# Graph attention and a mixture of experts on one core: rolled loops, a nop before each block maximum, and a later place for one block

### What does this kernel compute?

```python
# attention, per head; x is (3327, 256), adj is 0/1 with ones on the diagonal
keys, queries, values = n @ Wk[h], n @ Wq[h], n @ Wv[h]      # n = layernorm(x)
atts = queries @ keys.T / key_dim ** 0.5
atts = atts - 1e16 * (1.0 - adj)
atts = softmax(atts, axis=-1)
x = x + sum over h of (atts @ values) @ Wo[h]
# experts; xf = layernorm(x)
gate = softmax(relu(xf @ gw1 + gb1) @ gw2 + gb2)
top_w, top_idx = top_k(gate, 2);  top_w = softmax(top_w)
x = x + sum over chosen e of top_w * (gelu(xf @ we1[e] + be1[e]) @ we2[e] + be2[e])
```

### What does the change do?

Three things. In `project` and `mix` several Python loops, which wrote their bodies out, become hardware loops (`Fori`) on their engines; the loops of `attend` stay as they are. In `attend` VectorE gets a `nop` between the wait for a ring block and the instruction that takes its maximum, 1,456 times in all. On TensorE the one block of group 6 comes after all four score tiles of its group and no longer after the second.

```diff
@@ by_twos (TensorE in project; TensorE and SyncE in mix)
-    for two in range(CHUNKS // 2):
+    with eng.Fori(0, CHUNKS // 2) as two:
         for i in range(2):
             body(two * 2 + i, i)
@@ Normalise.moments_of (VectorE)
-            for c in range(first, end):
+            with v.Fori(first, end) as c:
@@ over_ahead (VectorE and ScalarE, in project and mix)
-    for two in range(TURNS):
+    with eng.Fori(0, TURNS) as two:
@@ project, SyncE
-            for two in range(TURNS):
+            with sp.Fori(0, TURNS) as two:
@@ attend, block_max (VectorE)
                 v.wait_ge(ring_full, n * RING + b + 1)
+                v.nop(nofuse=True)
                 r = ring[:, b % 2, 0:cols]
                 v.tensor_tensor_reduce(r, r, masks[parity][:, 0, bass.ds(tile * N + kb * MAXCOLS, cols)], 1.0, -3e38,
@@ attend, TensorE, in the loop over groups
                         for i in range(GROUPS[(g + 1) % NG]) if scored else ():
                             score(scored[0], scored[1], scored[2], scored[3], (g + 1) % NG, i)
-                            if g == 6 and i == 1:
-                                max_blocks()
+                        if g == 6:
+                            max_blocks()
                         for i in range(GROUPS[g - 1]):
                             weigh(s, u, h, g - 1, i)
@@ mix, over_tiles (TensorE and ScalarE)
-            for c in range(CHUNKS - 1):
+            with engine.Fori(0, CHUNKS - 1) as c:
@@ mix, SyncE (loads of att)
-            for c in range(1, CHUNKS):
+            with sp.Fori(1, CHUNKS) as c:
@@ mix, VectorE (att_low, add_projection)
-            for c in range(CHUNKS - 1):
+            with v.Fori(0, CHUNKS - 1) as c:
```

### What does the profiler show before the change?

How to read it: one execution, slowest core, us unless ns; L and a number is a source line. 1 busy time by engine, 2 the same in 40 slices (tenths; PEclk the granted TensorE clock), 3 DMA queues, 4 the chain that set the end, 5 groups by cost and what they waited for, 6 DMA issues and landing times. The chain is left out here.

```text
span 2393.1 us, 61600 instructions
## 1 busy us (share of the span) xinstructions
PE 2128.3 (89%) x23837; PEld 1726.8 (72%) x23838; DVE 1971.0 (82%) x4548; ACT 1767.0 (74%) x2572; POOL 554.0 (23%) x510
## 2 busy tenths in 40 slices
PE   3959999999999999999999999999999956517993
PEld 2637788888888888888888888888888845416883
DVE  4638999999999999999999999999999938673444
ACT  2447888888888888888888888888888743403541
POOL 3001212111111112111111112111111129205772
PEclk9979999999999999999999999999999978558997
DMA  5772233332333233332333233332332145505666
GB/s 144 178 202 69 79 89 87 92 90 74 98 82 94 80 89 87 93 90 74 98 82 94 80 89 87 93 91 74 98 82 49 33 160 177 129 0 109 152 149 210
DMA packets 190104, 240.99 MB, mean 101 GB/s; under 512 B 78752, under 2 KB 146080, under 8 KB 189600
## 3 DMA queue, kind: packets, MB, share of 16 engines
q1 hardware_dynamic: 177488, 207.87, 32.8%
q0 software_dynamic: 8832, 26.22, 3.7%
q10 hardware_dynamic: 3536, 3.41, 0.4%
HBM read 141.09 MB, written 29.49 MB: 71 GB/s over the span
## 5 line engine op out<-in xcount | busy, mean ns | idle before, releaser
L562 DVE TENSOR_TENSOR prob_hl<-prob,prob_hl 128x768 f16<-128x768 f32 (+1 forms) x728 | 751.5, 1032 | 40.7 <-ACT prob_hl L650 40.6
L648 ACT ACTIVATE prob<-scores 128x768 f32<-128x768 f32 (+1 forms) x832 | 727.0, 874 | 61.9 <-PE scores L721 54.6
L719 PE MATMUL scores<-Q,K 128*128 128x256 f16 x2704 | 738.1, 273 | 0.2 <-ACT prob_hl L650 0.2
L720 PE MATMUL scores<-Q,K 128*128 128x256 f16 x2704 | 737.9, 273 | 0.0
L650 ACT ACTIVATE prob_hl<-scores 128x768 f16<-128x768 f32 (+1 forms) x832 | 730.7, 878 | 0.0
L735 PE MATMUL outp<-V,prob_hl 128*128 128x129 f16 x5408 | 586.1, 222 | 2.6 <-DVE prob_hl L562 2.1
L737 PE MATMUL outp<-V,prob_hl 128*128 128x65 f16 x5408 | 564.1, 194 | 0.0
L549 DVE CUSTOM_DVE_ANT_0 ring<-ring,mask 128x512 f32<-128x512 f32 (+1 forms) x784 | 499.0, 673 | 56.9 <-PE ring L698 52.1
L698 PE MATMUL ring<-K,Q 128*128 128x512 f16 (+1 forms) x1456 | 504.8, 371 | 40.3 <-ACTq L665 24.9
L735 PEld LDWEIGHTS outp<-V,prob_hl 128*128 128x128 f16 x5408 | 490.6, 97 | 21.8 <-DVE prob_hl L562 3.4
L737 PEld LDWEIGHTS outp<-V,prob_hl 128*128 128x128 f16 x5408 | 483.3, 98 | 8.3
(11 more groups left out here) (181 smaller groups left out, 1950.6 us busy)
## 6 DMA issues: line engine op xcount, KB each, us to landing
K<-K SPq DMA_DIRECT2D x104, 416.0 KB, 4.0
stage<-in_adj SPq DMA_DIRECT2D x97, 416.0 KB, 3.3
stage<-in_adj_t SPq DMA_DIRECT2D x97, 416.0 KB, 4.2
stage<-in_we POOLq DMA_DIRECT2D x16, 512.0 KB, 5.2
q_dram<-qk SPq DMA_DIRECT2D x52, 128.0 KB, 2.5
K<-qk SPq DMA_DIRECT2D x52, 128.0 KB, 2.5
Q<-q_dram SPq DMA_DIRECT2D x104, 64.0 KB, 3.4
att_dram<-att SPq DMA_DIRECT2D x52, 128.0 KB, 2.2
```

Of the source, the lines that this page charges most:

```text
L562: v.tensor_tensor(prob_hl[:, g % 2, LO, 0:cols], prob[:, g % 2, 0:cols], prob_hl[:, g % 2, HI, 0:cols], ALU.subtract).then_inc(lo_done, 1)
L648: a.activation(prob[:, g % 2, 0:cols], scores[:, g % 2, 0:cols], ACT.Exp)
L719: pe.matmul(o, K[:, h, t * P:(t + 1) * P], Q[:, parity, h, :], start=True, stop=False)
L720: pe.matmul(o, K2[:, u, t * P:(t + 1) * P], Q2[:, u, :], start=False, stop=False)
```

### How long did it take before?

| what | value |
|---|---|
| median of 3 runs | 2,394.96 us (2,393.96 to 2,396.21) |
| profiled execution: its own time / its span | 2,394.96 us / 2,393.1 us |
| busy over the span: PE, DVE, ACT, POOL | 2,128.3, 1,971.0, 1,767.0, 554.0 us |
| 200 to 1,950 us (attention), busy: PE, DVE, ACT | 1,723.78, 1,621.45, 1,536.91 of 1,750 us |
| 60 to 120 us (projection), busy: PE, DVE, ACT | 56.42, 37.46, 29.06 of 60 us |
| 2,060 to 2,120 us (layer norm, gate), busy: PE, DVE, ACT | 24.59, 36.89, 21.31 of 60 us |
| granted TensorE clock, mean | 0.95 of full speed |

### What did the forecast say?

Attention, with TensorE and VectorE tied, was taken to bound the kernel. 2,395 + 28 (later block) + 14 (nop) + 5 (loops) = 2,442 us; predicted 2,440 us, range 2,402 to 2,500 us.

### What happened to the run time?

The kernel now needs 1.6% more time.

The kernel takes 2,433.22 us (median of 4 runs) against 2,394.94 us (median of 4): 38.3 us more, ratio 1.0163, 95% interval 1.0145 to 1.0180. The profiled execution took 2,433.68 us, with a span of 2,431.9 us.

The account below looks back on a forecast made before the run.

Parts of the forecast that it names:

- the nop's 14 us: Nop before all 1,456 block maxima in attention: 10 to 30 ns each, 15 to 40 us less slack, taken as 14 us.
- the later block's term: Moving group 6's block behind two more score tiles in attention: about 0.3 us over 102 steps, about 28 us.
- That attention decides, and that its two main engines are tied: Attention, some 1,750 of 2,393 us, sets the time; TensorE and VectorE wait for each other in its 104 head steps.
- at its start as the prediction says: In attention, TensorE waits for VectorE at the start of a block pair: 127.2 us over 384 waits.
- The step grows once VectorE's 0.62 + 0.32 us of standing still are used up: In an attention step, longer VectorE work lengthens the step only after its 0.94 us of standing still are used up.
- The block starts 0.66 us later: Group 6's block in attention follows two more TensorE score tiles, so VectorE starts it 0.66 us later.
- 0.32 us of it is absorbed and 0.3 us stays: In attention, VectorE's wait behind the moved block takes up 0.32 us of its delay; about 0.3 us per step remains.
- The loops cost about 5 us: Hardware loops in the stages around attention add some 5 us; a full queue pays nothing for a loop.
- register work in chains of short waits: Reason given for the loops' 5 us: register work in the short-wait chains of projection, layer norm and gate.

### Why was the prediction right in its direction and size, and which steps missed?

The whole change cost 38.3 us (2,394.9 to 2,433.2 us); forecast were 45 to 47 us slower, with 2,402 to 2,500 us as range. That the total came so near is in part luck: the nop's 14 us came for another reason than the one given, and the later block's term was rounded down towards what it cost.

**The main cause** is the later place of block 0 on TensorE, a little over half of the cost, and the nop in front of that same block on VectorE, some 10 us more. Alone, the later place took 2,414.5 us against 2,394.0 us, +20.5 us. With the nop added at this one block, 104 nops of 1,456, it was +30.6 us. In the whole change the attention stage grew by 33.5 us and the outer stages by 5 us.

**That attention decides, and that its two main engines are tied: right.** A head step is a ring: VectorE takes the maxima from block 0 to block 10; the end of block 10 frees the ring half that TensorE waits for; from there TensorE runs without a wait of note to block 0 of the next round, for which VectorE stands still. Before the change another branch ended last in front of the low half of group 6: TensorE's transposes of the row maxima, ScalarE's two copies of them (from 1009.56 us, after 0.69 us of waiting for the transposes), its exponentials of group 6, which stand behind these copies in its queue, and at 1011.56 us VectorE's low half. Block 0 sat beside it with 0.45 us to spare. TensorE being busy for 1,723.78 of 1,750 us told nothing of this; the waits between the block maximum on VectorE and the block's matmul on TensorE, 127.2 us in one direction and 56.8 us in the other, did. The 127.2 us are waits of weight loads, and most of them pass under matmuls that by the profile still run (the matmuls themselves were idle for this reason for 3.1 us); they stand in front of the second block of a pair, and not at its start as the prediction says (1018.09 us for the first, 1018.48 us for the second after 0.29 us of waiting). The Trainium skill, "Perfetto Trace Analysis", section "Identifying the Most-Contended Engine", warns that matmul busy time says little of how close TensorE is to its limit; the trace agrees, since all these waits lie in a stage in which TensorE reads as 98.5% busy.

**The step grows once VectorE's 0.62 + 0.32 us of standing still are used up: wrong.** They were never used up. With the later block alone VectorE stood still for 1.27 us in front of block 0, more than both waits together before (0.94 us), and the step grew all the same. The wait in front of the block is set by TensorE and took up nothing of the delay; what counts is the room between block 0 and the low half behind it.

**The block starts 0.66 us later: right.** It measured 0.65 us (from 1.58 to 2.23 us behind the start of the low half of group 5).

**0.32 us of it is absorbed and 0.3 us stays: the mechanism was right, the size off.** 28 us were forecast, 20.5 us came. The prediction's own numbers do not give its 28 us: 0.66 - 0.32 = 0.34 us, over 102 steps 35 us. So by its own numbers the term was 1.7 times what it cost, and the rounding hid half of that. The profile counts the idle time of 0.32 us from the end of the accumulator's read. But the low half need not wait for that end: with the later block it starts in the same instant as the read, 0.62 us after the block began, while before it began 1.07 us after. So the room was 0.45 us, and 0.65 - 0.45 = 0.20 us a step is what is left (16.79 to 16.98 us), times 104 about 20 us. With the block placed after three score tiles, 0.33 us later, the kernel took 2,395.0 us, +1.1 us with an interval that holds zero: a delay within the room costs nothing that shows.

**The nop costs 10 to 30 ns each at 1,456 places, 14 us: about the right sum for a wrong reason.** Its place decides and not its number. Alone it cost 2.4 us and left the regular step at 16.79 us. Where the block is there already, rows follow one another as before. Where VectorE stands waiting, it starts 0.10 us later, 0.63 in place of 0.53 us after TensorE's weight load. Before, the room behind block 0 swallowed that; with the later block the room is used up, and every step pays: 17.09 us in place of 16.98 us. With the nop at that block only, the step was 17.09 us; with it at the other 1,352 blocks and not there, 16.98 us, and the time 25.2 us above the kernel before. So the two edits cost more together than the sum of each alone (attention +33.5 us against 19.3 us for the later block and 2.4 us for the nop), and the forecast added them as if each had its own price. The rows that the prediction gives for its 10 to 30 ns do not show the overlap of under 0.1 us that it takes from them (elsewhere in the trace it is 0.08 us), and an overlap is not the price of a nop. In the trace of the kernel after, the rows of the nop's line are these, with shortest, median and longest time in ns; first all of them, then the one at block 0 of the step shown above, and between them TensorE's weight load for this block:

```profile
L548 DVEq EVENT_SEMAPHORE  x1456: 21/21/16051, 161.1 to 1954.0; - x182
...
1030.46 0.10 PEld L699 LDWEIGHTS ring<-K,Q 128*128 128x128 f16 x1
...
L548 DVEq EVENT_SEMAPHORE  x1: 21/21/21, 1031.0 to 1031.0; - x1
```

The nop stands on VectorE's queue (DVEq) and takes 21 ns in the median. At block 0 it stands at 1031.0 us, 0.5 us behind the weight load, which is where the maximum itself began without it, and the maximum begins at 1031.09 us. So the nop now ends the wait, and the maximum follows some 0.1 us behind it. The Trainium skill, "PSUM — Partial Sum Buffer", section "Engine vs sequencer instructions", says that a nop is run by the sequencer and not by the datapath; the trace agrees, as the 1,456 nops stand on the queue and the engine's own rows stayed at 4,548. What fills the 0.10 us, of which the nop's row is only 21 ns, no run shows.

**The loops cost about 5 us: right in size, the reason open.** Alone they cost 5.8 us. Nearly all of it is in projection: attention begins at 159.3 us and not at 153.7 us, and ScalarE waits 28.8 us for stores of K in place of 9.2 us, while its waits for TensorE fell from 35.4 to 20.7 us. In the whole change projection grew by 3.4 us and the stage up to the end of the sorting by 1.6 us; with the loops alone that second stage did not grow (210.0 us against 210.4 us), so the 1.6 us are not shown to be theirs. The reason given (register work in chains of short waits) was not shown either: the row that grew is a wait for a DMA.

**The sum.** By times: later block 20.5, nop at block 0 some 10, nop at the others some 5 (3 of them in the steps that change chunks: 0.15 + 0.11 us in each of 12 chunks), loops 5.8: 41 us against 38.3 us measured. The 5 us are the difference of two runs whose intervals overlap (1.0074 to 1.0108 and 1.0089 to 1.0123). Projection alone varied from kernel to kernel (152.2 to 154.1 us without the loops, 157.1 and 159.3 us with them), so the attention stage by itself is the cleaner measure, from one profiled execution of each kernel. From its 1,795.6 us it grew by 19.3 us with the later block alone, by 31.2 us with the nop at block 0 as well, by 24.0 us with the nop at all other blocks instead, by 2.4 us with all the nops alone, and by 33.5 us in the whole change. So of these 33.5 us the later block is 19.3, the nop at block 0 11.9, and all other nops the 2.3 us that are left (4.7 us where block 0 has none; one profile of each does not settle this difference). With the 3.4 and 1.6 us of the outer stages that makes 38.5 us.

### What carries over to other kernels?

In a step that repeats with two engines tied to each other, ask of every edit which wait stands behind it, and measure that room from start to start, not from the end of an instruction's last row. Here a delay of 0.33 us, below the room of 0.45 us, was free, and of one of 0.65 us the 0.20 us above the room were paid in every step. So two small edits at one place can cost more than their sum. The nop cost nothing that shows where VectorE was busy; it cost where VectorE stood waiting and that wait was on the ring that sets the step.

### What did the runs show of the hardware that was not expected?

- The next VectorE instruction can start together with the accumulator's read that ends a block maximum: with the later block alone both the low half and the read, 0.14 us long, start at 1019.71 us. The read's 141 ns (mean in the kernel after, 205.8 us over 1,456) are thus no time of their own there.
- A nop behind the wait delays the block maximum by 0.10 us where VectorE stands still (0.63 in place of 0.53 us after the weight load). In the rest of a regular step it shows no cost: with all 1,456 nops alone the step kept its 16.79 us.
